# Attention with three score banks, one value bank and a division in four parts

**Profile.** The page is one execution under the profiler, slowest core; times in us unless marked ns, Lnnn a source line. Parts: engine busy times, 40 slices in busy tenths (PEclk is TensorE's granted clock), DMA queues, the critical chain, the costliest instruction groups (busy, mean ns, idle before and its releaser), DMA issues.

```text
span 862.7 us, 8200 instructions; the slowest of 8 cores (841.7 to 862.7 us)
## 1 busy us (share of the span) xinstructions
PE 766.7 (89%) x2980; PEld 511.8 (59%) x2980; DVE 510.2 (59%) x794; ACT 493.6 (57%) x440; POOL 32.4 (4%) x65
## 2 busy tenths in 40 slices
PE   1898878967369999999999999779999999999998
PEld 1485666856255335344344338647777777777775
DVE  5474777974257777777876877433744566351302
ACT  1006616564006676576656767578999998793100
POOL 0102000001000000000000001000000000000000
PEclk9999998989578999999999999869999999999999
DMA  8995989783946737548444255705427535451001
GB/s 258 297 312 160 322 247 309 217 286 84 286 89 169 202 110 220 148 143 242 147 144 146 78 191 158 233 32 198 156 71 266 194 108 173 167 147 51 25 1 49
DMA packets 59464, 147.41 MB, mean 171 GB/s; under 512 B 6712, under 2 KB 30328, under 8 KB 56456
## 3 DMA queue, kind: packets, MB, share of 16 engines
q1 hardware_dynamic: 51856, 119.56, 45.1%
q0 software_dynamic: 7568, 27.33, 10.6%
HBM read 123.54 MB, written 23.33 MB: 170 GB/s over the span
## 4 chain that ended last, share of the span: by engine, by line
PE 61%; DVE 13%; DMA 5%; ACT 3%; issue 3%; SPq 1%; DVEq 0%; ACTq 0%
PE ps L1309 18%; PE ps L1226 13%; PE ps L1326 9%; PE ps L1206 3%; PE ps L1315 3%; PE ps L1209 3%; PE ps L1179 3%; ACT decs_sb L627 2%; DVE ctx_t_sb L1000 2%; DMA qs_sb<-qh_scratch 2%; DMA xt_sb<-xt_d 2%; DMA cods_sb<-dcodes_d 2%; PE ps L1173 1%; PE ps L1322 1%; DVE rec_sb L992 1%
## 5 line engine op out<-in xcount | busy, mean ns | idle before, releaser
L627 ACT ACTIVATE decs_sb<-decs_sb,cuts_sb 128x3072 f32<-128x3072 f32 (+2 forms) x170 | 326.1, 1924 | 2.8
L1309 PE MATMUL ps<-h_sb,gu_ring_sb 128*128 128x256 f32 (+1 forms) x704 | 164.6, 388 | 0.0
L1309 PEld LDWEIGHTS ps<-h_sb,gu_ring_sb 128*128 128x128 f32 (+1 forms) x704 | 132.0, 190 | 28.2 <-issue 9.1
L707 ACT ACTIVATE pt_sb<-ps 128x512 f32<-128x512 f32 x136 | 80.9, 597 | 89.6 <-PE ps L1206 44.8
L627 ACT ACTIVATE decs_sb<-cods_sb,cuts_sb 128x3072 f32<-128x3072 int32 (+3 forms) x34 | 65.1, 1919 | 46.6 <-DMA cods_sb<-dcodes_d 46.5
L1226 PE MATMUL ps<-pt_sb,v_fix_sb 128*33 128x512 f32 x160 | 91.2, 655 | 0.0
L1326 PE MATMUL ps<-x_sb,d_ring_sb 128*128 128x256 f32 (+1 forms) x352 | 81.8, 385 | 0.0
L1098 PE MATMUL ps<-xt_sb,wkc_sb 128*128 128x256 f32 x256 | 62.2, 401 | 18.0 <-DMA xt_sb<-xt_d 9.5
L753 DVE SCALAR_TENSOR_TENSOR decs_sb<-cods_sb,decs_sb 128x1024 f32<-128x1024 f32 (+3 forms) x36 | 74.7, 2079 | 1.7
L1326 PEld LDWEIGHTS ps<-x_sb,d_ring_sb 128*128 128x128 f32 (+1 forms) x352 | 65.0, 190 | 17.4 <-issue 9.3
L1098 PEld LDWEIGHTS ps<-xt_sb,wkc_sb 128*128 128x128 f32 x256 | 50.4, 201 | 30.2 <-issue 12.8
(11 more groups left out here) (150 smaller groups left out, 815.0 us busy)
## 6 DMA issues: line engine op xcount, KB each, us to landing
wm_sb<-wmod_d POOLq DMA_DIRECT2D x40, 512.0 KB, 10.3
stash<-decs_sb SPq DMA_DIRECT2D x27, 512.0 KB, 4.0
cods_sb<-gcodes_d SPq DMA_DIRECT2D x21, 512.0 KB, 6.2
cods_sb<-ucodes_d SPq DMA_DIRECT2D x21, 512.0 KB, 5.7
cods_sb<-dcodes_d SPq DMA_DIRECT2D x21, 512.0 KB, 5.2
gu_ring_sb<-stash SPq DMA_DIRECT2D x18, 512.0 KB, 6.0
xt_sb<-xt_d SPq DMA_DIRECT2D x8, 1024.0 KB, 15.7
xtok_sb<-x_d SPq DMA_DIRECT2D x8, 1024.0 KB, 12.4
```

Of the source, the lines that this page charges most:

```text
L627: ins = act.activation(decs[0:rows, b:b + count, 0:cols], source[0:rows, b:b + count, 0:cols], ACT.Prelu, scale=scale, bias=cuts[0:rows, i ...
L707: act.activation(pt[at % PT_RING][:], st_ps[at % 2], ACT.Exp, scale=SCALE).then_inc(p_ready, 1)
L1309: last = pe.matmul(out, w[:, k * n:(k + 1) * n], h2[:, k, :], start=(k == 0), stop=False)
```

**Old kernel.**

| | before |
|---|---|
| median of 3 runs, us | 866.82 |
| profiled execution, us | 864.49 |
| span of its slowest core (core 4), us | 862.7 |
| spans of the eight cores, us | 841.7 to 862.7 |
| TensorE busy | 89% |
| VectorE busy | 59% |
| ScalarE busy | 57% |
| mean granted clock of core 4 | 0.937 |

**Task.**

```python
mod = (silu(c) @ wmod).reshape(1, 6, 1, -1)          # sa, ca, ga, sb, cb, gb
h = layernorm(x) * (1 + ca) + sa
q, k, v = rope(h @ Wq), rope(h @ Wk), h @ Wv
attn = softmax(causal(q @ k.T / sqrt(32)))            # in f32, 4 query heads per key head
x = x + ga * ((attn @ v) @ Wo)
h = layernorm(x) * (1 + cb) + sb
x3 = relu(h @ Wg + lora) * (h @ Wu + lora)            # Wg, Wu, Wd = NF4[codes] * absmax
x = x + gb * (x3 @ Wd + lora)
```

**Patch.** The three score banks take turns, and the value product runs three steps behind the scores. The value sums have one bank; ScalarE copies it to the new tile `o_sb` after the third exponential of the next group, and the division reads that copy. The division is made of four parts, run after row maxima 3, 4, 5 and 6. The second decoded unit of a group moves behind them, its last piece behind `place_max`. `o_sb` takes the room of one tile of output weights, so four tiles are there ahead and four are loaded while the product runs.

```diff
--- before.py
+++ after.py
@@ -169,20 +169,21 @@
 NMAX = len(MAXES)
 MAX_AT = {s: j for j, s in enumerate((0, 1, 3, 4, 5, 7, 8, 9, 11))}
 TURN_AT = 14
-LAG = 2
+LAG = 3
+ST_BANKS = 3
 QK = 3 * HD
 ROWS = QK + 2 * HPG
 PT_RING = 4
 GROUP_BUFS = 3
 WQ_RING = 2
-WO_RING = 5
+WO_RING = 4
 
 LINES = len(CHAIN)
 UNIT_BUFS = 6
 LEAD = 3
 
-DECODE_AT = {1: (0, 0), 2: (0, 1), 3: (0, 2), 6: (1, 0), 7: (1, 1), 8: (1, 2)}
-DIVIDE_AT = 5
+DECODE_AT = {0: (0, 0), 1: (0, 1), 2: (0, 2), 7: (1, 0), 8: (1, 1)}
+DIVIDE_AT = {3: 0, 4: 1, 5: 2, 6: 3}
 LINES_AT = (4, 11)
 RING, D_RING = 4, 5
 DOWN_LAG = 2
@@ -300,6 +301,7 @@
             pt = [sb(f"pt{b}", [P, HALF], on=st) for b in range(PT_RING)]
             ctx_t = sb("ctx_t", [P, KD, OWN], on=st)
             wo = sb("wo", [P, WO_RING, D], on=st)
+            o_sb = sb("o_sb", [P, HALF], on=st)
         with ExitStack() as st:
 
             gu_ring = [sb(f"gu_ring{b}", [P, D], on=st) for b in range(2 * RING)]
@@ -315,7 +317,7 @@
             used = 2 * RING * D + 2 * KD * OWN + 6 * OWN + RING * 2 * P + D
             sb("gap3", [P, GROUP_BUFS * group_cols + PT_RING * HALF + KD * OWN - used], on=st)
             d_ring = [sb(f"d_ring{b}", [P, D], on=st) for b in range(D_RING)]
-        outer.enter_context(nc.sbuf_tensor("room", [P, GROUP_BUFS * group_cols + PT_RING * HALF + KD * OWN + WO_RING * D], F32))
+        outer.enter_context(nc.sbuf_tensor("room", [P, GROUP_BUFS * group_cols + PT_RING * HALF + KD * OWN + D_RING * D], F32))
         squares = v_var[:].rearrange("p i g c -> p (i g c)")[:, 0:KD * OWN].rearrange("p (k t) -> p k t", t=OWN)
 
         ps = outer.enter_context(nc.psum_tensor("ps", [P, 8, HALF], F32))
@@ -324,8 +326,8 @@
         v_ps = [ps[:, 4 + b, :] for b in range(2)]
         kq_ps = [ps[:, 6 + b, :] for b in range(2)]
         s_ps = [ps[:, 2 * b:2 * b + 2, :] for b in range(2)]
-        st_ps = [ps[:, 4 + b, :] for b in range(2)]
-        o_ps = [ps[:, 6 + b, :] for b in range(2)]
+        st_ps = [ps[:, 4 + b, :] for b in range(ST_BANKS)]
+        o_ps = ps[:, 4 + ST_BANKS, :]
         wo_ps = [ps[:, j // 2, j % 2 * OWN:(j % 2 + 1) * OWN] for j in range(KD)]
         y_ps = [ps[:, 4 + j // 2, j % 2 * OWN:(j % 2 + 1) * OWN] for j in range(KD)]
         mean_ps, var_ps, r2_ps = ps[:, 4, 0:OWN], ps[:, 5, 0:2], ps[:, 6, 0:OWN]
@@ -351,7 +353,7 @@
         (kones_in, cand_set, s_done, s_used, nm_ready, st_done, p_ready, p_used, o_copied, rec_step, wo_in) = (
             sem(n) for n in ("kones_in", "cand_set", "s_done", "s_used", "nm_ready", "st_done", "p_ready",
                              "p_used", "o_copied", "rec_step", "wo_in"))
-        wo_used, late_wo_in = sem("wo_used"), [sem(f"late_wo_in{k}") for k in range(KD - WO_RING)]
+        o_free, wo_used, late_wo_in = sem("o_free"), sem("wo_used"), [sem(f"late_wo_in{k}") for k in range(KD - WO_RING)]
         o_done, xres_in, x1_ready, mean_done, centred, squared, var_done, r2_ready, r2_done, n2_ready, h2_ready = (sem(n) for n in (
             "o_done", "xres_in", "x1_ready", "mean_done", "centred", "squared", "var_done", "r2_ready", "r2_done", "n2_ready", "h2_ready"))
         (lora_in, z_done, z_copied, up_done, relu_done, x3_done, gu_used, d_used, y_done, y_ready, dlora_in, y_out) = (
@@ -695,6 +697,13 @@
                 for q in LATE_Q:
                     copy_q(q)
 
+                def copy_o(g):
+
+                    act.wait_ge(p_used, NS * (g + 1))
+                    if g:
+                        act.wait_ge(o_copied, g)
+                    act.activation(o_sb[:], o_ps, ACT.Copy).then_inc(o_free, 1)
+
                 act.wait_ge(roped_ready, len(KQ_USES))
                 for g in range(NKV):
                     units = ahead(units_of_group, g)
@@ -704,10 +713,13 @@
                         act.wait_ge(st_done, at + 1)
                         if at >= PT_RING:
                             act.wait_ge(p_used, at - PT_RING + 1)
-                        act.activation(pt[at % PT_RING][:], st_ps[at % 2], ACT.Exp, scale=SCALE).then_inc(p_ready, 1)
+                        act.activation(pt[at % PT_RING][:], st_ps[at % ST_BANKS], ACT.Exp, scale=SCALE).then_inc(p_ready, 1)
+                        if g and s == LAG - 1:
+                            copy_o(g - 1)
                         for n, first in zip(units[:1] if g == NKV - 1 else units, LINES_AT):
                             if first <= s < first + LINES:
                                 line(n, s - first)
+                copy_o(NKV - 1)
                 tile_lines(STASHED, range(LINES))
                 tile_lines(STASHED + 1, range(PASSES_BEFORE_X1))
                 act.activation(work[:, 3, :], vmask[:, 0, 0:2], ACT.Sqrt)
@@ -972,35 +984,37 @@
                                       s_ps[at % 2][0:2 * HPG, 0, 0:P].unsqueeze(1).to_broadcast(shape),
                                       ident[0:2 * HPG, 0:2 * HPG].unsqueeze(2).to_broadcast(shape), ALU.mult).then_inc(s_used, 1)
 
-                def divide(g):
-
-                    o = o_ps[g % 2]
-                    dve.wait_ge(p_used, NS * (g + 1))
-                    if g:
-                        dve.wait_ge(o_copied, g)
+                def divide(g, part):
+
+                    if part == 0:
+                        dve.wait_ge(o_free, g + 1)
+                        if g:
+                            dve.wait_ge(o_copied, g)
+                        else:
+                            for b in range(2):
+                                dve.wait_ge(roped_out[b], all_stores(b, len(KQ_USES)))
+                        chain.link(dve.transpose(turned[:], o_sb[:]))
+                        for t in range(2):
+                            sums = slice((2 * t + 1) * HD, (2 * t + 2) * HD)
+                            last = dve.reciprocal(rec_col[sums, :], turned[sums, :].rearrange("p (b c) -> p b c", c=HD)[:, :, 0])
+                        chain.link(last)
+                    elif part == 1:
+                        for t in range(2):
+                            sums = slice((2 * t + 1) * HD, (2 * t + 2) * HD)
+                            last = dve.transpose(rec[2 * t * HD:(2 * t + 1) * HD, :].rearrange("p (b c) -> p b c", c=HD),
+                                                 rec_col[sums, :].unsqueeze(2).to_broadcast([HD, HALF // HD, HD]))
+                        last.then_inc(rec_step, 1)
+                        dve.wait_ge(rec_step, g + 1)
                     else:
-                        for b in range(2):
-                            dve.wait_ge(roped_out[b], all_stores(b, len(KQ_USES)))
-
-                    chain.link(dve.transpose(turned[:], o))
-                    for t in range(2):
-                        sums = slice((2 * t + 1) * HD, (2 * t + 2) * HD)
-                        last = dve.reciprocal(rec_col[sums, :], turned[sums, :].rearrange("p (b c) -> p b c", c=HD)[:, :, 0])
-                    chain.link(last)
-                    for t in range(2):
-                        sums = slice((2 * t + 1) * HD, (2 * t + 2) * HD)
-                        last = dve.transpose(rec[2 * t * HD:(2 * t + 1) * HD, :].rearrange("p (b c) -> p b c", c=HD),
-                                             rec_col[sums, :].unsqueeze(2).to_broadcast([HD, HALF // HD, HD]))
-                    last.then_inc(rec_step, 1)
-                    dve.wait_ge(rec_step, g + 1)
-                    for t in range(2):
+                        t = part - 2
                         at = 2 * t * HD
                         for hh in range(HPG):
                             head = slice(hh * P, (hh + 1) * P)
-                            last = dve.tensor_tensor(ctx_t[hh * HD:(hh + 1) * HD, g, t * P:(t + 1) * P], o[at:at + HD, head],
+                            last = dve.tensor_tensor(ctx_t[hh * HD:(hh + 1) * HD, g, t * P:(t + 1) * P], o_sb[at:at + HD, head],
                                                      rec[at:at + HD, head], ALU.mult)
-                    chain.link(last)
-                    dve.tensor_scalar(ctx_t[:, g, :], ctx_t[:, g, :], w_v[:, g:g + 1], None, ALU.add).then_inc(o_copied, 1)
+                        if t:
+                            chain.link(last)
+                            dve.tensor_scalar(ctx_t[:, g, :], ctx_t[:, g, :], w_v[:, g:g + 1], None, ALU.add).then_inc(o_copied, 1)
 
                 for j in range(NMAX):
                     row_max(0, j)
@@ -1015,18 +1029,21 @@
                             row_max(g + 1, j)
                         if j in DECODE_AT:
                             decode(units[DECODE_AT[j][0]], DECODE_AT[j][1])
-                        if g and j == DIVIDE_AT:
-                            divide(g - 1)
+                        if g and j in DIVIDE_AT:
+                            divide(g - 1, DIVIDE_AT[j])
                     if g + 1 < NKV:
                         place_max(g + 1)
+                        decode(units[1], 2)
                         sum_mods(tiles)
                     else:
+                        decode(units[1], 2)
```

(19 more changed lines are left out.)

**Forecast.** TensorE was taken to set the pace in the attention loop, stalled by VectorE's undivided division. At most 22 us of stalls less 5 us of costs gave a gain of 17 to 19 us: 849 us, range 842 to 860.

**Outcome.** New time over old: 0.9692, so faster.

The changed kernel took 841.13 us (median of 5 runs), the one before 867.22 us (median of 5); the ratio is 0.9692, 95% interval 0.9647 to 0.9737. The forecast was 849 us with a range from 842 to 860.

The account below looks back on a forecast made before the run.

Parts of the forecast that it names:

- This step of the prediction: Attention loop: TensorE's idle wait behind the undivided division also halves its clock; six groups lose up to 3.7 us each, 22 us at most.
- The price put on the single value bank: Attention, between two groups: copying the only value bank, about 0.6 us, was to stall TensorE 0.3 us per group.
- uneven interleaving: Attention groups: imperfect interleaving was to cost 0.3 us per group; with the copy's stall, 6 x 0.6 = 3.6 us.
- The late tile of weights: Output product: the fourth late tile, wanted some 10.5 us later against landings of 4.0 to 11.8 us, costs no more than 1 us.
- 22 - 5 us: Whole kernel: at most 22 us from six groups' stalls less 5 us of costs, given as a gain of 17 to 19 us.
- The stall and its price: Attention: TensorE waits at the diagonal score block for VectorE's whole division, up to 3.7 us in each of six groups.
- the charge against them: The 5 us set against the 22 us: 3.6 us for copy and interleaving, 0.8 us at the end, up to 1 us late tile.
- the copy at the end: End of the attention: the value bank's copy adds 0.8 us, mostly beside the output products.

**Why the kernel got faster, and where the prediction went wrong.**

**The main cause is the division, cut into four parts.** VectorE used to run one group's whole division (5.5 us) between the sixth and the seventh row maximum of the next, while TensorE stood before the diagonal score block, which waits for the seventh maximum. A group is here one key head with its four query heads; the attention goes through eight of them. With the cut and the moved decode pieces alone, on two score banks and two value banks, the kernel took 848.94 us against 867.26 us of the kernel before beside it, and a group 30.5 us in place of 34.3 us. With everything but these two it took 860.84 us and a group 33.7 us on average. The decode pieces are not the cause: with the cut and the old places the later groups are at 30.5 us (on another chip, and there but for two cores whose clock was at 0.81), with the new places and no cut mostly at 34.1 to 34.2 us.

**A stall costs more than its idle time.** This step of the prediction held: TensorE idles 1.9 us, and after it a pair of value products shows 1.92 us in place of 1.05 us, so that six groups would give up to 22 us, 3.7 us each. They gave 22.9 us, a little over that bound, because some groups of other cores than the one read had lost more (35.75 us). Groups with the same wait of 1.8 us took 32.5 us where the granted clock stayed at 1.00 and 34.05 us at 0.95; in the kernel before there are also some of 35.75 us at 0.90. So the wait is worth 2.0 us and the fall to the lower of the two levels (1.2 GHz in place of 2.4 GHz) about 1.5 us more, at times twice that. The Trainium skill, page "TensorE: Matmul & The Clock Gate", section "What's actually happening", has the array at 1.2 GHz when idle and at 2.4 GHz when busy; the nearly doubled product behind the wait (1.92 against 1.05 us) agrees.

**The price put on the single value bank was wrong.** The prediction took 0.3 us of stall per group for ScalarE's copy and 0.3 us for uneven interleaving, 3.6 us in all. The groups measure 30.49 us in the changed kernel, with one value bank and the copy, and 30.45 us with two value banks and no copy: 0.04 us per group. The first has a third score bank and the greater distance of the values as well, so the price of the bank by itself, on two score banks, is not shown. In the timeline of the changed kernel's core 2 the copy (ACT, `o_sb_sb<-ps`) runs beside the next score products, and the first value product starts with no gap of its own:

```profile
387.23 0.73 PE L1223 MATMUL ps<-qs_sb,ks_sb 104*128 104x512 f32 x2
387.34 0.60 ACT L705 ACTIVATE o_sb_sb<-ps 128x512 f32<-128x512 f32 x1 [0.38 <-PE ps L1243]
387.57 0.43 PEld L1190 LDWEIGHTS ps<-ks_sb,qs_sb 96*128 96x128 f32 x2
...
388.36 0.14 PEld L1243 LDWEIGHTS ps<-pt_sb,v_fix_sb 128*33 128x33 f32 x2 [0.36 <-ACT o_sb_sb L705]
388.37 1.05 PE L1243 MATMUL ps<-pt_sb,v_fix_sb 128*33 128x512 f32 x2
...
391.01 0.14 PEld L1243 LDWEIGHTS ps<-pt_sb,v_fix_sb 128*33 128x33 f32 x2 [0.36 <-ACT pt_sb L716]
```

The copy ends at 387.94 us and the product starts at 388.37 us. The 0.36 us without a weight load ahead of it stand in steps without a copy too, as at 391.01 us; they are not the copy's.

**The depth of the pipeline was not priced.** Three score banks and values three steps behind the scores shorten the first group only, from 30.9 to 28.4 us. With the cut alone it is 31.2 us, with one tile of weights more loaded late 31.1 us, and with the banks, the distance and the copy but no cut 28.3 us. Some 0.6 us of this return at the end, where one more value product is left over (28.1 to 28.7 us from the last placed maximum to the last value product). Part of the rest comes with the clock, which starts the attention at its lower level (0.50 over the first 5.5 us of core 0 in both kernels). These are core 0's windows behind the start, before:

```profile
256.90:266.90 10.00, 9.90 (x28) 4.67 (x27) 7.14 (x7) 4.54 (x8) 0.00 (x0) 0.77 1.00 222
```

and in the changed kernel:

```profile
262.40:272.40 10.00, 10.00 (x34) 5.51 (x33) 8.33 (x8) 6.77 (x10) 0.00 (x0) 0.92 0.99 220
```

TensorE issues 34 matmuls in place of 28 in those 10 us, at a mean clock of 0.92 in place of 0.77. Not all of the gain is clock: core 2 of the changed kernel had a mean clock of 0.83 over its first group, as the cores before (0.82 to 0.84), and took 29.4 us against their 30.9; the other seven had 0.87 to 0.88 and took 28.2 us. So about 1.5 us come without the clock, the 0.6 us of the moved product perhaps among them, and some 1.2 us with it. That TensorE reaches full clock sooner because it has more score products to issue fits these numbers and is not shown. Nor were the bank and the distance tried apart.

**The late tile of weights was counted with the wrong sign.** The prediction gave it up to 1 us of loss, because its load might land late, and took what follows the attention as unchanged. The output product took 27.6 us against 27.5 us. What moved is another load. The fourth late tile holds back four modulation loads of 512 KB in GpSimd's queue until the codes for ScalarE's next passes have been asked for. The passes and the norm behind them start earlier, TensorE waits 1.5 us in place of 3.5 us for the norm's squares, and the 32 small products behind that wait take 4.3 us in place of 6.4 us, because its clock falls less. In the kernel before, the stretch from the output product to the first gate product took 23.7 us; with the late tile alone, 19.6 us, and 864.01 us for the kernel; in the changed kernel 19.4 us. With the cut alone it was 25.2 us: there the wait was 4.6 us and the products took 7.0 us. This gain belongs to the first chip: on the second the wait was 1.0 us in every core with three late tiles and with four, and the stretch 21.6 and 20.6 us. The Trainium skill, page "DMA: Bandwidth & Descriptors", section "Issuing engines are not separate DMA queues", says that transfers of all issuing engines run on the same 16 DMA engines and interleave. That SyncE's load of codes is waited for 12.0 us with GpSimd's loads issued ahead of it and 10.0 us with them behind it, in the mean of the cores, agrees with it.

**The sum, and the step that failed.** Measured: 22.9 us from six groups, 2.6 from the first less 0.6 at the end, 4.3 from the norm stretch, less 1.4 elsewhere, is 27.8 us of mean span, and 26.1 us by the medians. Forecast were 22 - 5 us. The stall and its price were right; the charge against them failed. It put 3.6 us on the copy and uneven interleaving, where 0.2 us was measured (with the third score bank in place); 0.8 us on the copy at the end, where the output product begins 0.5 us behind the last value product in both kernels; and 1 us on the late tile, whose product grew by 0.1 us. The 0.6 us at the end belong to the value product that moved there. And it took two terms as nothing, the first group's 2.6 us and the norm stretch's 4.3 us: nearly 7 us of gain. The range, 842 to 860 us, was built around that charge and missed by 0.9 us.

**What to carry to other kernels.**

Where two engines feed each other by turns, other work that one of them does in between has to be cut into pieces that the buffers between them can cover. Here pieces of 1.2 to 1.6 us between two row maxima cost nothing, and one of 5.5 us cost a stall in every group; VectorE's total busy time, 59%, hid this. Price a wait of TensorE at the idle time plus what the clock takes behind it: here 1.9 us became 3.7 us in the usual group. And when a load moves in one queue, look at which loads of its own and of other queues change places with it.

**What the runs showed that was not expected.**

- The same wait of 1.8 us was followed by a fallen clock in some groups and not in others of one core: 32.5 us at 1.00, 34.05 us at 0.95. The kernel before has 35.75 us at 0.90 and 32.62 us at 1.00 in turn on core 1.
- On the second chip core 4 ran a group at a clock of 0.81 with TensorE busy all through, 35.6 us in place of 30.5 us.
- On that chip the kernel before took 881.55 us, 14 us more than on the first, so only comparisons on one chip count. The gate, up and down products of the two kernels profiled there took 298 and 299 us at a mean granted clock of 0.92, against 281 us at 0.99 on the first.
- A wait of TensorE cost twice in the norm as well: 3.5 us of it ahead of 32 small products of 6.4 us, against 1.5 us ahead of the same products in 4.3 us.
